# A five-stage graph network: the dense work of the node tiles moves into the loops over edge groups

## The edit

All dense blocks are gone. There is one block; each engine runs a prelude and then the five stages as one program. The dense work on node tile i is done inside the loop over the edge groups, as soon as the group count `needed(i)` has been added: its steps (product, statistics, normalisation, transpose, wide product, store) are placed at fixed steps k of the loop by a `Schedule`. x isn't kept in SBUF: the tiles are loaded and stored through DRAM in rings of three. Indices and local destinations of all edges stay in SBUF; so do the edge weights from `messages2` on. The first stage gathers raw rows of the input x and normalises each gathered row itself (four `bn_stats`, four `bn_aggr`, one square root, one reciprocal, one shift and four ScalarE activations a group) before the product. In `messages1` the second half of the sums is one f32 product a tile instead of three bf16 products with a split by VectorE. PSUM buffers for the sums go from four to two in the first three stages. `x`'s columns are reordered on the host so that the vector components are contiguous.

```diff
-TURN_EDGES = STAGED * BATCH_EDGES
+RING = 3
+NEAR = 3
+CHUNK = 4
+    def needed(i):
+        if i == NT - 1:
+            return GROUPS
+        q = (i + 1) * P / N
+        drift = (E * q * (1 - q)) ** 0.5 / GROUP_EDGES
+        return min(GROUPS, int(-(-(q * E / GROUP_EDGES + min(3.0, 8 * drift + 0.25)) // 1)))
...
-        x = sb(top, "x", [P, NT, P])
+        gathered = sb(top, "gathered", [P, SLOTS, GROUP, P])
+        src_index = sb(top, "src_index", [P, TILES], I32)
+        local = sb(top, "local", [P, TILES])
...
+        class Schedule:
+            def __init__(self, lag, last_step):
+                self.begin = [needed(i) + lag for i in range(NT)]
+                self.steps = self.begin[-1] + last_step + 1
+            def at(self, k):
+                return [i for i in range(NT) if self.begin[i] == k]
...
-        def gather_all(e, gathered, index, source, rows_used):
-            for g in range(GROUPS):
-                b, at = place(g)
-                if g % BATCH_GROUPS == 0:
-                    e.wait_ge(idx[b], 16 * (g // BATCH_GROUPS // STAGED + 1))
-                if g >= SLOTS:
-                    e.wait_ge(sems[rows_used], g - SLOTS + 1)
+        def gather(e, g, index, source, rows_used):
+            if g >= SLOTS:
+                e.wait_ge(sem[rows_used], g - SLOTS + 1)
+            for t in range(GROUP):
+                col = g * GROUP + t
+                e.indirect_dma_start(
+                    gathered[:, g % SLOTS, t, :], None, source[:, :],
+                    bass.IndirectOffsetOnAxis(ap=index[:, col:col + 1], axis=0)).then_inc(slot(g), 16)
...
+                    gather_all(e, src_index, a["x"], "relu")
...
+                        if k < GROUPS:
+                            hit_of(e, sel, k)
+                            await_rows(e, k)
+                            if k >= 2:
+                                e.wait_ge(sem["var"], k - 1)
+                            for t in range(GROUP):
+                                done = e.bn_stats(stats[:, k % 2, t, :], gathered[:, k % SLOTS, t, :])
+                            done.then_inc(sem["bn"], 1)
+                            e.wait_ge(sem["bn"], k + 1)
+                            for t in range(GROUP):
+                                done = e.bn_aggr(mv[:, k % 4, t, :], stats[:, k % 2, t, :])
+                            done.then_inc(sem["var"], 1)
...
+                            for t in range(GROUP):
+                                done = e.activation(y[:, g % 3, t, :], gathered[:, g % SLOTS, t, :], ACT.Relu,
+                                                    bias=shift[:, g % 4, t:t + 1], scale=rstd[:, g % 4, t:t + 1])
+                            done.then_inc(sem["relu"], 1)
...
+                        if 0 <= k - 2 < GROUPS:
+                            g = k - 2
+                            e.wait_ge(sem["relu"], g + 1)
+                            e.wait_ge(sem["hit"], g + 1)
+                            if g >= 2:
+                                e.wait_ge(sem["added"], g - 1)
+                            for t in range(GROUP):
+                                e.matmul(sums[:, g % 2, 0:WINDOW], y[:, g % 3, t, :], sel[:, g % 4, t, :],
+                                         start=t == 0, stop=t == GROUP - 1)
+                            for t in range(GROUP):
+                                done = e.matmul(sums[0:1, g % 2, PART:PART + WINDOW], ones[:, 0:1], sel[:, g % 4, t, :],
+                                                start=t == 0, stop=t == GROUP - 1)
+                            done.then_inc(sem["summed"], 1)
+                        for i in plan.at(k - 3):
+                            e.wait_ge(sem["t_hT"], i + 1)
+                            e.wait_ge(sem["added"], needed(i))
+                            if i:
+                                e.wait_ge(sem["t_x"], i)
+                            e.matmul(p_agg[:, 0:P], hT[:, i % 2, :], w["root0"][:, :], start=True, stop=False)
+                            e.matmul(p_agg[:, 0:P], acc[:, 0, node(i)], w["rel0"][:, :], start=False,
+                                     stop=True).then_inc(sem["t_sum"], 1)
...
-            hit = sb(st, "hit", [P, 4, GROUP, WINDOW], BF16)
+            hit = sb(st, "hit1", [P, 4, GROUP, WINDOW])
-            def split(e, g):
-                second = mess[:, g % 2, :, P:2 * P]
-                upper = mess[:, g % 2, :, :].rearrange("p t f -> p (t f)").bitcast(BF16) \
-                    .rearrange("p (t f e) -> p t f e", t=GROUP, e=2)[:, :, P:2 * P, 1]
-                e.wait_ge(sems["second"], g + 1)
-                e.tensor_tensor(rest[:, g % 2, :, :], second, upper, ALU.subtract).then_inc(sems["rest"], 1)
-                e.wait_ge(sems["rest"], g + 1)
-                e.tensor_tensor(flat(last_bits[:, g % 2, :, :]), flat(rest[:, g % 2, :, :]),
-                                high(flat(rest[:, g % 2, :, :])), ALU.subtract).then_inc(sems["last_bits"], 1)
...
-                for t in range(GROUP):
-                    for n, bits in enumerate((high(mess[:, g % 2, t, P:2 * P]), high(rest[:, g % 2, t, :]),
-                                              last_bits[:, g % 2, t, :])):
-                        done = e.matmul(sums[:, g % 4, PART:PART + WINDOW], bits, hit[:, g % 4, t, :],
-                                        start=False, stop=t == GROUP - 1 and n == 2, skip_group_check=True)
+                            for t in range(GROUP):
+                                done = e.matmul(sums[:, g % 2, PART:PART + WINDOW], mess[:, g % 2, t, P:2 * P],
+                                                hit[:, g % 4, t, :], start=t == 0, stop=t == GROUP - 1)
```

More of the change, by code:

```diff
@@ L122, in build, with weight_of @@
[L122 to L131, removed]
+        w = {}
+        weights = []
+        def weight_of(name, shape, src):
+            w[name] = sb(top, "w_" + name, shape)
+            weights.append((w[name], src))
@@ L146, in by_component @@
             return ap.rearrange("p (k c) -> p k c", k=3)
[L150 to L178, removed]
@@ new lines, in gather, with gather_all @@
+        def gather(e, g, index, source, rows_used):
[6 more added lines that the diff above has]
+                    bass.IndirectOffsetOnAxis(ap=index[:, col:col + 1], axis=0)).then_inc(slot(g), 16)
+        def gather_all(e, index, source, rows_used):
+            for g in range(GROUPS):
+                gather(e, g, index, source, rows_used)
@@ new lines, in end_pass_sync, with count, store @@
+        def end_pass_sync(e, name, rings):
+            for ring in rings:
+                for i in range(NT - RING, NT):
+                    await_ring(e, ring, i)
+            e.wait_ge(sem["arrived"], 4)
+            e.sem_clear(range(sem[SIGNALS[0]].num, sem[SIGNALS[-1]].num + 1))
+            e.sem_inc(go[name], 1)
+        def count(e):
+            return e.value_load(passes[0:1, 0:1], min_val=1, max_val=MOST_PASSES)
+        def store(e, name, i, dst, src):
+            await_ring_free(e, name, i)
+            e.dma_start(dst, src).then_inc(sem[f"{name}{i % RING}"], 16)
@@ new lines, in stage_messages2, with weighted_sums, multiply_rows @@
+            return sync, scalar, vector, gpsimd, tensor
+        def weighted_sums(e, k, sel, weight, sums, which):
+            if k < GROUPS:
+                hit_of(e, sel, k)
+            if 0 <= k - 1 < GROUPS:
+                weigh(e, sel, weight, k - 1)
+            if 0 <= k - 3 < GROUPS:
+                accumulate(e, sums[:, (k - 3) % 4, 0:WINDOW].unsqueeze(1), k - 3, which)
+        def multiply_rows(e, k, sel, sums):
+            if 0 <= k - 1 < GROUPS:
+                g = k - 1
+                e.wait_ge(sem["weighed"], g + 1)
+                await_rows(e, g)
+                if g >= 4:
+                    e.wait_ge(sem["added"], g - 3)
+                for t in range(GROUP):
+                    done = e.matmul(sums[:, g % 4, 0:WINDOW], gathered[:, g % SLOTS, t, :], sel[:, g % 4, t, :],
+                                    start=t == 0, stop=t == GROUP - 1)
+                done.then_inc(sem["summed"], 1)
@@ new lines, in stage_conv0, with sync, gpsimd, vector @@
+        def stage_conv0(st, weight, rel_first, rel_index):
+            sel = sb(st, "sel3", [P, 4, GROUP, WINDOW])
+            rowbuf = sb(st, "rowbuf3", [P, RING, REL * P])
+            sums = ps(st, "sums3", [P, 4, 512])
+            p_rel = ps(st, "p_rel1", [P, 2, 512])
+            plan = Schedule(3, 3)
+            def sync(e):
+                with e.Fori(0, count(e)) as turn:
+                    e.dma_start(rel_index[:, :], rel_cols).then_inc(sem["rel_in"], 16)
+                    for k in range(plan.steps):
+                        for i in plan.at(k - 2):
+                            e.wait_ge(sem["t_row"], i + 1)
+                            store(e, "row_out", i, relations1.rearrange("(r n) f -> n r f", r=REL)[real(i), :, :],
```

(83 more changed lines are left out.)

2368 lines of the change are left out of this document (1139 added, 1229 removed).

## The program it belongs to

```python
edge_index = stack([src, dst])
h = maximum(_layernorm(x), 0);  x = x + L0(h, edge_index, ...)
h = maximum(_layernorm(x), 0);  x = x + L1(h, edge_attr_4, edge_attr_8, src, dst, node_type_5, ...)
h = maximum(_layernorm(x), 0);  x = x + L2(h, edge_index, edge_weight, ...)
h = maximum(_layernorm(x), 0);  x = x + L3(h, edge_index, edge_type_3, edge_weight, ...)

# L0
agg = segment_sum(x[src], dst);  out = agg @ W_rel.T + b_rel + x @ W_root.T
# L1: s = features[:, :32], v = features[:, 32:] as [N, 32, 3]; w = the radial network of an edge, [E, 4, 32]
m0 = concat([w[:, 0] * se * sh0, w[:, 3] * einsum('ecx,ex->ec', ve, sh1) / sqrt(3)])
m1 = concat([w[:, 1] * se * sh1, w[:, 2] * ve * sh0])
agg0, agg1 = segment_sum(m0, dst) / 4, segment_sum(m1, dst) / 4
# then agg @ W_down, plus a product chosen by the species of the node, silu and gates
# L2
em = relu(layer_norm(concat([x[src], x[dst]]) @ msg_w + msg_b) * msg_g + msg_beta) * edge_weight
messages = segment_sum(em, dst) / count
h_new = relu(layer_norm(concat([x, messages]) @ upd_w + upd_b) * upd_g + upd_beta)
out = gate * h_new + (1 - gate) * x
# L3, twice
hr = einsum('nd,rde->rne', h, w_rel[l]);  agg = segment_sum(hr[edge_type, src] * edge_weight, dst)
h = agg + h @ w_root[l] + b_conv[l] + x @ w_skip[l] + b_skip[l]
```

## The kernel as it stood

| | before |
|---|---|
| time, median of 3 | 13,964.42 us |
| the profiled execution's own time | 13,954.21 us |
| its span in the profile | 13,952.4 us |
| PE busy | 7,426.7 us (53%) |
| DVE busy | 4,744.9 us (34%) |
| ACT busy | 2,978.2 us (21%) |
| POOL busy | 8,414.5 us (60%) |
| mean bandwidth of DMA | 51 GB/s |

### Profiler output for the unedited kernel

One profiled execution on the slowest core, in us unless ns is written; L12 is line 12 of the kernel. 1 busy time (PEld: TensorE's weight loads), 2 busy tenths in 40 slices (PEclk: granted clock), 3 DMA queues, 4 the chain that ended last, 5 costly groups with the idle time before them and its releaser, 6 DMA issues. The chain is left out here.

```text
span 13952.4 us, 136317 instructions
## 1 busy us (share of the span) xinstructions
PE 7426.7 (53%) x33836; PEld 6322.9 (45%) x33836; DVE 4744.9 (34%) x15143; ACT 2978.2 (21%) x12595; POOL 8414.5 (60%) x9044
## 2 busy tenths in 40 slices
PE   4666666757777777745656555533333342333333
PEld 3666666734444444545555555433232342333332
DVE  3000000256666666845555555511111111111111
ACT  1000000245555555523333333400000010000000
POOL 5666666366666664156656565566666646666665
PEclk7555555555555555955555555755555565555555
DMA  2111111111111111122222222211111131111112
GB/s 79 46 47 47 47 47 47 37 44 47 47 47 47 47 47 30 36 59 60 61 60 61 61 61 55 68 47 48 47 48 47 47 83 48 48 47 47 47 47 57
DMA packets 704279, 712.13 MB, mean 51 GB/s; under 512 B 371961, under 2 KB 546454, under 8 KB 703286
## 3 DMA queue, kind: packets, MB, share of 16 engines
q0 software_dynamic: 266240, 545.79, 15.0%
q1 hardware_dynamic: 437254, 157.61, 4.5%
HBM read 629.62 MB, written 73.05 MB: 50 GB/s over the span
## 5 line engine op out<-in xcount | busy, mean ns | idle before, releaser
L311 POOL DMA_INDIRECT gathered<-table,index x3328 | 3348.8, 1006 | 2155.2 <-issue 957.6
L311 POOL DMA_INDIRECT gathered_conv<-rel_table,index_conv x3328 | 3165.9, 951 | 1642.2 <-issue 983.5
L383 PE MATMUL sums_conv<-select_conv,gathered_conv 128*128 128x48 f32 x6656 | 1514.8, 414 | 3310.0 <-issue 3168.8
L383 PEld LDWEIGHTS sums_conv<-select_conv,gathered_conv 128*128 128x128 f32 x6656 | 1454.0, 330 | 3370.9 <-issue 3225.4
L311 POOL DMA_INDIRECT gathered_sum<-table,index_sum x1664 | 1584.3, 952 | 831.4 <-issue 476.4
L339 DVE TENSOR_TENSOR acc<-acc,sums_conv 128x48 f32 x832 | 170.5, 205 | 4138.2 <-remote 3255.7
L1281 PE MATMUL p_near<-near_rows,spread 48*128 48x128 f32 x3328 | 861.5, 438 | 1140.4 <-DVE spread L1225 772.7
L1281 PEld LDWEIGHTS p_near<-near_rows,spread 48*128 48x128 f32 x3328 | 739.8, 325 | 1189.3 <-DVE spread L1225 789.7
L847 ACT ACTIVATE along<-gathered,sh 128x32 f32<-128x32 f32 x4992 | 1109.3, 308 | 493.3 <-DVE dot L876 433.3
L383 PE MATMUL sums_sum<-select_sum,gathered_sum 128*128 128x48 f32 x3328 | 826.9, 389 | 683.5 <-issue 650.9
L819 PE MATMUL p_path<-paths,hidden 32*128 32x512 f32 x832 | 853.5, 1129 | 527.8 <-DVE mess L884 405.1
(11 more groups left out here) (179 smaller groups left out, 11111.6 us busy)
## 6 DMA issues: line engine op xcount, KB each, us to landing
gathered<-table,index POOLq DMA_INDIRECT x3328
gathered_conv<-rel_table,index_conv POOLq DMA_INDIRECT x3328
near_dst<-local_rows SPq DMA_DIRECT2D x416, 96.0 KB
rel_table<-rowbuf SPq DMA_DIRECT2D x194, 192.0 KB, 2.1
gathered_sum<-table,index_sum POOLq DMA_INDIRECT x1664
table<-rowbuf SPq DMA_DIRECT2D x194, 64.0 KB, 1.5
near_rows<-window_table SPq DMA_DIRECT2D x416, 24.0 KB
radial_in<-in_radial_cols SPq DMA_DIRECT2D x104, 64.0 KB
```

Source lines behind the costliest of these rows:

```text
L311: e.indirect_dma_start(gathered[:, g % SLOTS, t, :], None, source[:, :], bass.IndirectOffsetOnAxis(ap=index[:, b, at + t:at + t + 1], axis ...
L383: done = e.matmul(sums[:, g % 4, 0:WINDOW], gathered[:, g % SLOTS, t, :], sel[:, g % 4, t, :], start=t == 0, stop=t == GROUP - 1)
```

## Timing with the edit

The kernel now needs 5.9% less time.

The kernel takes 13,144.51 us after the change (median; 13,135.88 to 13,149.10), against 13,965.06 us for the kernel before on the same chip. The ratio is 0.9411, 95% interval 0.9401 to 0.9422: faster by 820.6 us. The forecast was 12,850 us with a range of 12,100 to 13,500; the time lies in the range, 294 us above the likeliest case.

A forecast was written before the change was run, and what follows sets the result against it. Five gather-bound edge stages were taken to bound the kernel. Stage terms of 2,400 + 2,850 + 2,750 + 2 x 2,350, plus 250 outside, gave 12,950 us; partly vanished waits made it 12,850, range 12,100 to 13,500.

The forecast's parts named there:

- Of the 1,452 us some 250 stay: Stretches outside the edge loops: 250 us remain for index preparation, loop filling and draining, and last tiles; 1,200 us go.
- First stage 2,400 us: First edge stage: TensorE rises from 1,489 us by about 400, still below the gathers; stage counted at 2,400 us.
- First message stage 2,850 us, the tight one: First message stage: TensorE rises from 1,892 to about 2,400 us, plus 250 dense; 2,850 us expected, 250 more.
- Second message stage 2,750 us: Second message stage: some 350 us of VectorE work added to 1,457; 2,750 us expected.
- The plain stages lose their small loads, 50 us of gain, and a partial gain from vanished waits: Plain convolution stages: lost index and weight loads gain 50 us in all; partly vanished 3 us waits lower 12,950 to 12,850.
- The sum: Whole kernel: 2,400 + 2,850 + 2,750 + 2 x 2,350 + 250, or 12,950 us; vanished waits bring it to 12,850.
- The rival: Edge loops: TensorE can't use its pauses; first three stages lengthen by 500, 1,000, 200 us; about 14,200 us; slower: chance 0.07.

## Afterwards

### Why the time fell by 821 us, and where the prediction held and missed

**The main cause.** The six stretches before, between and after the gather loops, in which no edge rows were gathered, took 1,452 us of the span; with the dense work of the tiles woven into the loops, 253 us are left outside. That is -1,199 us, of which 147 come from the opening stretch: it held the dense block that made the first stage's table (117 us of its 178), and with raw rows gathered that block is gone. The loops grew from 12,500 to 12,878 us, +378, and the two make up the -821 us of the spans (13,952.4 to 13,131.7). That the placing of the tiles does it, and not the rest of the change, was shown by undoing it alone: with every tile started after its stage's last edge group the kernel took 14,964.9 us, with loops of 12,550 us and 2,413 us outside them. It is even 993 us slower than the kernel before, since the tiles, one every four steps, take longer when they run alone in the new program (2,413 us outside the loops against 1,452); woven in, that time is hidden.

**"Of the 1,452 us some 250 stay": right.** 253 us stayed.

**"First stage 2,400 us": wrong, and the step of the forecast that failed.** It took 2,768 us, 368 more; that alone exceeds the 294 us by which the forecast was low. The prediction priced the stage by TensorE's busy time (+400 us, "still below the gathers, if it overlaps as freely as now") and put the normalisation of every gathered row, which the change brings in, at nothing. TensorE's busy time didn't rise at all (1,489 to 1,488 us): the dense products came in, but the count product became cheap as `ones` turned into the loaded operand (808 us of products before, 304 after). What came in was a chain over four engines for every group: statistics on VectorE (busy 215 to 1,223 us), square root and normalisation on ScalarE (0 to 978 us), then the product, then the addition, and the tiles' own chain across the same engines. No engine was over 60% busy, yet GpSimd waited 737 us for a free slot, which ScalarE's normalisation now gives back, against 338 us before: 399 us more, in a stage 371 us longer. Runs took it apart: with the row normalisation left out of the stage it took 2,435 us; with the normalisation but no tiles in the loop 2,572; with both 2,768, against 2,397 with neither, in the kernel before, whose sums had four PSUM buffers. A third PSUM buffer for the sums gave 64 us of it back (2,704 us; the kernel 13,077.8 us, ratio to before 0.9361, interval 0.9346 to 0.9377). Moving the wide product a step later, which took away TensorE's longest wait of the stage, gave nothing (2,773 us), nor did sixteen slots for eight (2,767 us). Which link of the chains makes up the other 307 us stays open.

**"First message stage 2,850 us, the tight one": tight, but mis-sized.** It took 2,690 us, 160 less. TensorE's busy time was forecast well (2,400 + 250 against 2,590 us measured, 96% of the stage), so the size that was wrong is what this work adds to the stage. The forecast added 250 us, as much as the whole of the dense work; a stage that is 96% full took 82 us more than before. With the tiles outside the loop it took 2,559 us, 49 less than before, and the tiles then added 131. With the three bf16 products and their split on VectorE put back, TensorE's busy time fell to 2,150 us, VectorE's rose from 1,309 to 1,852, and the stage fell to 2,658 us only, for a kernel of 13,103.5 us (ratio 0.9374, interval 0.9358 to 0.939). The exchange for the f32 product thus costs about 32 us of this stage.

**"Second message stage 2,750 us": 74 us too high.** It took 2,676 us, 64 less than before, with 273 us more of VectorE's work in it (1,457 to 1,730). With the tiles out of the loop it took 2,686 us, so its tiles are free.

**"The plain stages lose their small loads, 50 us of gain, and a partial gain from vanished waits": wrong.** The loads went and the stages stayed: 2,375 to 2,369 and 2,380 to 2,375 us. The sum was lowered by another 100 us for the same waits, so it leaned on them twice. The waits come with the gathers themselves, as runs that left a part out show. With no gathers the first convolution stage took 893 us and VectorE never waited over 2.5 us for the sums; with the gathers but a quarter of the products the second took 2,336 us; with one product more a group they took 2,379 and 2,380; with sixteen slots 2,366 and 2,374.

**The sum.** Against the stages' forecasts: +368, -160, -74, +19, +25, and +3 outside, together +181 on 12,950 us, which is 13,131, the span. That the range held the result rests in part on misses of opposite sign. The rival (14,200 us, the loops lengthened by 1,700 us since TensorE can't use the pauses) had the direction of the first stage right (+500 expected, +371 found), but not the message stages (+1,000 and +200 expected, +82 and -64 found).

### What to carry to other kernels

Dense per-tile work between gather loops can be worth weaving in even where the loop's compute engine ends up 96% busy: here it took 2,160 us away outside the loops and gave 328 back within them. When a stage gets new work, count the links of the chain that a buffer must pass before it is free, and the buffers of each link, beside the busy time of each engine: a stage without any engine over 60% lost 371 us, while one at 96% lost 82. Take a cause for a wait into a sum only when a row shows it, and only once. When a change trades a pass for work in a loop, as the raw rows do here (147 us saved outside, up to 333 us paid inside), price the two apart.

### What the runs showed of the hardware that was not expected

**Signals that come late while gathers run.** A stretch of the first convolution in the kernel after, some rows of the timeline (start, duration, engine, what, and in brackets the idle time before it). L1189 is the product of a group, eight records each, and L253 VectorE's addition, which waits for the signal that the group is summed:

```profile
9489.42 8.77 PE L1189 MATMUL sums<-sel,gathered 128*128 128x48 f32 x40 [4.50 <-DVE sel L244]
...
9511.12 1.94 PE L1189 MATMUL sums<-sel,gathered 128*128 128x48 f32 x8 [7.98 <-DVE sel L244]
...
9522.63 0.95 POOL L227 DMA_INDIRECT gathered<-relations,rel_index  x1 [0.30 <-issue]
9527.14 0.21 DVE L253 TENSOR_TENSOR acc<-acc,sums 128x48 f32 x1 [16.07 <-remote]
9527.26 0.95 POOL L227 DMA_INDIRECT gathered<-relations,rel_index  x1 [3.68 <-remote]
...
9534.23 0.20 DVE L253 TENSOR_TENSOR acc<-acc,sums 128x48 f32 x1 [6.30 <-remote]
```

Counted from the start of the stage, the addition at 9527.14 is the 198th. The product records of the 198th group are the last eight of the 40 that end at 9498.19, 29 us earlier; the block at 9511.12 is already the 200th group. The trace's semaphore events tell where the time goes. The gathered rows of the 198th group had landed by 9487.73, so late rows aren't the cause. Its signal comes at 9527.00, and it releases VectorE and GpSimd together: the gather at 9527.26 needs the slot of that same group. The signals of the 199th to 201st group come at 9534.09, 9534.18 and 9534.27, 0.09 us apart, though one group's products take 1.9 us. So what is late is the signal, and not the rows or, as far as records with modelled ends can tell, the products. In the whole stage the addition starts 10.2 us after the end of its group's records in the median, and 39 us at most. In a kernel whose first convolution leaves its gathers out, no two recorded signals are closer than 1.7 us, and no wait for one is longer than 2.5 us.

In this stage VectorE waits so for 1,642.4 us in 158 waits, and a gather costs 2,369 / 1,664 = 1.42 us in place of the 1.25 us at which GpSimd can issue. Which part of a gather holds the signals back (issue on GpSimd, the descriptors, or the traffic of the rows) wasn't tried and stays open. For pricing, the pace measured in a loop is the figure to use, not busy plus issue.

**The granted clock didn't follow TensorE's busy share, and one figure of it is misleading.** The granted clock is 0.50, the 1.2 GHz level, through the first message stage after, with TensorE busy 2,590 of 2,690 us. It is 0.57 in the first stage after, with 1,488 of 2,768 us, and 0.50 again in the first convolution, with 878 of 2,369 us. In the Trainium skill, "TensorE: Matmul & The Clock Gate", part 1 on the HAM clock gate, the default is throttled and "activity releases the throttle". Taken as an average over a stage, this case's rows don't order the clock that way. Within the first stage a rise can be seen. In the kernel after, TensorE had run wide products of 448 and 480 columns from 1000.69 on, and from 1004 to 1007 us the granted clock is 1.00, the 2.4 GHz level; it is 0.50 again from 1008:

```profile
1003.94 1.02 PE L531 MATMUL sums<-sel,y 128*128 128x48 f32 x8
1007.96 1.91 PE L531 MATMUL sums<-sel,y 128*128 128x48 f32 x8 [1.61 <-DVE acc L390]
```

The same four products of a group take 1.02 us at the one level and 1.91 at the other. In the kernel with the tiles out of the loop, the window of the first stage shows 1.00 from end to end, and yet they take 1.91 us:

```profile
1000.80 1.91 PE L531 MATMUL sums<-sel,y 128*128 128x48 f32 x8 [0.54 <-issue]
```

The trace of that run has no clock event before 2,643.8 us, so its 1.00 rests on no event; by its products that stage ran at the 1.2 GHz level, like the others.
